# A bias row broadcast as two rounded parts, two products moved to other places in TensorE's order, and one expert's sum moved from TensorE to VectorE

## The chip, the cores and the metric

The kernel runs on one Trainium2 chip, on 8 cores, one batch per core; the cores don't talk to each other. The metric is the device time of one execution in microseconds, which is that of the slowest of the 8 cores. A change of 0.3% (0.21 us) is about what a measurement of this kernel can tell from none.

## The reference

Each core gets one batch of 256 tokens with 128 channels. A modulated layer norm, 12 layers of attention without softmax, a gated residual, a second modulated layer norm and a mixture of 8 experts of which each token keeps two:

```python
mod = (silu(c) @ wmod).reshape(8, 6, 1, -1)          # sa, ca, ga, sb, cb, gb
h = layernorm(x) * (1 + ca) + sa
for i in range(12):                                    # linear attention, 16 heads of 8
    q, k, v = split(h_i @ Wqkv[i].T + bqkv[i])
    y = (q @ k.T * 8 ** -0.5) @ v                      # per head
    h_i = y @ Wproj[i].T + bproj[i] + h_i
x = x + ga * h_12
h = layernorm(x) * (1 + cb) + sb
comb = top-2 of softmax(h @ Wg.T), renormed
for e in range(8):
    a, b = split(h @ W1[e].T + b1[e])
    out += ((a * sigmoid(b)) @ Wo.T + bo) * comb[:, e]
x = x + gb * out
```

## The kernel before

There is no softmax, so the 12 layers are run on 128x128 products and not on the 256 tokens: `k`, `gv`, `m`, `q`, `gq`, `s`, `gs` are 128x128 tiles, and two matrices, `t` and `u` (the running linear map, and it times the Gram matrix of the normed tokens), are kept in PSUM banks (`t_bank`, `u_bank`) to which each layer adds. All engines' work is written out by hand, in the order in which each engine runs it; semaphores (`S[...]`) join them. Nothing is rescheduled: an engine that waits holds everything behind it in its own order.

**Start.** TensorE (PE) first runs 8 products of ones. ScalarE (ACT) issues three small loads from its own queue (`c_mod`, the bias columns, `bkv_rows`), loads the sigmoid table and makes `silu_bc`; PE makes the modulation columns from it; ACT copies them out and then scales the second half of the normed tokens, `w` (L631). PE then runs `rows_mm` (L357): a product of a 128x128 tile of ones with `bkv_rows`, a tile of zeros whose first row holds the k and v biases of layers 0 and 1; it spreads the 256 biases of layer 1 over all partitions. ACT copies that bank to `bkv_sb[:, 1]` (L634). Behind it on PE stand the products of `w` (`ones_g` and the Gram matrix), the layer 0 products, and the two identity products that put the first `t` and `u` into their banks (L385, L387). `rows_bank` is the bank `u_bank`, so the second of them waits for ACT's copy.

**A layer** on PE (L409 on): `m`, then q, gq, k and gv, then `s` and `gs`, then `weights_ahead` (a 256 column product two layers ahead), the four products that close the layer (k, gv, t, u), and `lost_bias(layer + 2)`, a product of one column. Layer 0 does two of these last, for layers 1 and 2. GpSimd (POOL) makes the bias tiles `gv_bias`, `gq_bias`, `u_bias` (L246 on) one layer at a time; VectorE (DVE) adds them while it copies the banks out. For layer 1 DVE makes the gq bias itself (`copy_gq`).

**End.** The second norm and the turned activations `h_hi`, `h_lo` are made around 48 to 53 us. The biases of the experts are put into PSUM ahead of each unit by `bias(n)`, a product of 512 columns in the one-pass format fp32r. A unit is one of 7 experts by one of 2 token halves, 14 units; ACT makes the sigmoid, DVE the gated product `gm` (L953), POOL adds the first six experts' `gm` into `acc`, ten sums of 128x256 (L330). The eighth expert (`TURNED`) is computed turned. In the tail PE turns `acc` and the seventh expert's `gm` into one bank (`gather`, eight transposes for two halves), then runs the products with the output weights, first of the turned expert (`gm_turned`, made by DVE, L1023), then of `acc_t`; DVE adds up the output.

Of the kernel before, what the change touches and what calls it, by code (L numbers as in the profile page):

```python
# [7 lines left out]
P = 128  # L8
# [16 lines left out]
def adaln_attention_moe(nc, x, c_mod, w_layer, b_kv, b_cols, wmod_rest, wg_t, w1_t, b1_sel, wo_t, bo_row, consts, out):  # L25
# [5 lines left out]
    NJ = H // P  # L31
# [12 lines left out]
    BY_ACT = (8, 9, 10, 11, 13)  # L44

    with ExitStack() as ctx:
# [28 lines left out]
        def lost(layer):  # L75
# [21 lines left out]
        bkv_sb, bkv_rows = sb("bkv_sb", [P, L, 2 * P]), sb("bkv_rows", [P, 4 * P])  # L97
        bcol_sb = sb("bcol_sb", [P, 2, L])
# [53 lines left out]
        names = """rows_cleared rows_mm bkv_first_ready wp_in x_in c_mod_in wmod_in bcol_in bkv_rows_in bkv_second_in bkv_third_in bkv_in b1_sel_in b1_cols_in b1_wide_in small_in  # L152
# [12 lines left out]
            hidden_done sig_ready gm_ready acc_step gate_part_done up_part_done sig_turned_ready gm_turned_ready  # L165
# [49 lines left out]
        def _(pool):  # L215
# [21 lines left out]

            nc.gpsimd.memset(head_fill[:], float(HEAD) ** -0.5).then_inc(S["mask_step"], 1)
# [7 lines left out]
            def bias_tiles(layer):  # L246

                if layer == 2:
                    pool.wait_ge(S["bkv_second_in"], 16)
                if layer == 4:  # L250
                    pool.wait_ge(S["bkv_third_in"], 16)
                if layer == 8:
                    pool.wait_ge(S["bkv_in"], 16)
                nc.gpsimd.tensor_scalar(gv_bias[:, layer, :], bkv_sb[:, layer, SECOND], g_col[:], None,  # L254
                                        ALU.mult).then_inc(S["gv_bias_ready"], 1)
                if 1 < layer < LAST:
                    pool.wait_ge(S["bq_ready"], 2 * layer)
# [76 lines left out]
        def _(pe):  # L334
# [21 lines left out]
            pe.wait_ge(S["bkv_rows_in"], 16)  # L356
            mm(rows_bank[:, BOTH], ones[:], bkv_rows[:, 2 * P:4 * P]).then_inc(S["rows_mm"], 1)  # L357
# [28 lines left out]
            pe.wait_ge(S["bkv_first_ready"], 1)  # L386
            mm(u_bank[:, FIRST], ident[:], u0_t[:], stop=False)  # L387
# [21 lines left out]
            for layer in range(L):  # L409
# [44 lines left out]
                if layer + 2 <= LAST:  # L454
                    if layer == 0:
                        pe.wait_ge(S["ahead_ready"], 1)
                    else:
                        pe.wait_ge(S["bq_ready"], 2 * (layer + 1))
                    weights_ahead(layer + 2)
                if layer == 0:  # L460
                    pe.wait_ge(S["u_ready"], 1)
                    next_gv()
# [12 lines left out]
                if layer < LAST:  # L475
# [37 lines left out]
            pe.wait_ge(S["sel_ready"], 1)  # L513
            pe.wait_ge(S["b1_ready"], 1)
# [97 lines left out]
        def _(act):  # L612
# [3 lines left out]
            act.dma_start(bkv_rows[0:1, :], b_kv[0:2].rearrange("(o l) c -> o (l c)", o=1)).then_inc(S["bkv_rows_in"], 16)  # L616

# [15 lines left out]
            act.wait_ge(S["rows_mm"], 1)  # L633
            nc.scalar.activation(bkv_sb[:, 1, :], rows_bank[:, BOTH], ACT.Copy).then_inc(S["bkv_first_ready"], 1)  # L634
# [7 lines left out]
            nc.scalar.activation(beta_mean[:], beta[:], ACT.Copy, scale=1.0 / P).then_inc(S["beta_mean_ready"], 1)  # L642

# [5 lines left out]
            def copy_lost(layer):  # L649

                act.wait_ge(S["lost_done"], max(layer, 2))
# [11 lines left out]
            for layer in range(L):  # L663
# [21 lines left out]
                if layer == 0:  # L685
                    copy_lost(1)
# [6 lines left out]
                if layer + 2 <= LAST:  # L693
# [48 lines left out]
        def _(dve):  # L742
# [116 lines left out]
            nc.vector.tensor_copy(k[:], k_bank[:, FIRST]).then_inc(S["k_ready"], 1)  # L859
            dve.wait_ge(S["gv_done"], 1)  # L860
# [9 lines left out]
            for layer in range(L):  # L870
# [13 lines left out]
                elif layer < LAST:  # L884
# [6 lines left out]
                    if layer == 1:  # L891
                        copy_gq(bq_left[:, 1:2])
                    else:
                        dve.wait_ge(S["gq_bias_ready"], layer - 1)
# [123 lines left out]

            dve.wait_ge(S["b1_cols_in"], 16)
# [64 lines left out]
```

## Time and profile before

| | us |
|---|---|
| runs of the kernel before (3) | median 71.6, 71.4 to 71.64 |
| the profiled execution, whole time | 71.31 |
| its span, slowest core (core 4) | 69.5 |
| spans of the 8 cores | 68.6 to 69.5 |
| PE busy | 65.7 (95%) |
| POOL, DVE, ACT busy | 43.1, 42.0, 37.3 |

The profile is of one execution. Its whole time is 1.8 us above its span, which is start and end outside the records. The busy time of PE is a sum of records that overlap: a matmul in fp32 is recorded as two passes, and the next pass starts before the record of the last one ends. So the pace of PE is read from start to start.

### The profile page before, as it was taken

What the parts mean: (1) busy time and instruction counts of PE and PEld (TensorE: products, weight loads), DVE (VectorE), ACT (ScalarE), POOL (GpSimd) and SP (SyncE); (2) the same over time, 40 slices, a digit from 0 to 9 for tenths busy, and PEclk for the clock granted to TensorE, in tenths of its full rate; (3) what the DMA queues carried; (4) which work ended last, traced back from release to release, by engine and by line L of the source; (5) the groups of instructions that cost most, each with busy time, mean ns of one, the idle gap of its engine ahead of it and who ended that gap; (6) DMA issues with size and microseconds to landing.
All of it is one profiled execution on the core that took longest, in us unless ns stands there. A gap on an engine that the chain in (4) does not pass through costs nothing.

```text
span 69.5 us, 1486 instructions; the slowest of 8 cores (68.6 to 69.5 us)
## 1 busy us (share of the span) xinstructions
PE 65.7 (95%) x459; PEld 60.6 (87%) x459; DVE 42.0 (60%) x162; ACT 37.3 (54%) x119; POOL 43.1 (62%) x79
## 2 busy tenths in 40 slices
PE   3999999999999999999999999999999999999940
PEld 3998999999999999999999999888778787879930
DVE  0074454537282828685766858760795999878260
ACT  0653416344425252868695944794951799847400
POOL 6437080386966395999999997407007939997000
DMA  0897998999999989999730000000000000000002
GB/s 0 211 167 172 323 278 206 251 283 361 389 249 320 300 289 347 276 219 202 224 112 17 0 0 0 0 9 0 0 0 0 5 0 0 0 0 0 9 0 75
DMA packets 5002, 9.20 MB, mean 132 GB/s; under 512 B 1393, under 2 KB 2417, under 8 KB 4738
## 3 DMA queue, kind: packets, MB, share of 16 engines
q1 hardware_dynamic: 4560, 8.89, 45.3%
q10 hardware_dynamic: 434, 0.21, 1.0%
q8 instruction: 4, 0.07, 0.4%
q14 instruction: 4, 0.03, 0.2%
HBM read 8.97 MB, written 0.13 MB: 131 GB/s over the span
## 4 chain that ended last, share of the span: by engine, by line
PE 93%; DVE 2%; issue 1%; POOL 0%; DVEq 0%; POOLq 0%
PE bank L336 92%; PE bank L339 2%; DVE out_sb L1035 1%; DVE base L1029 1%; POOL ones L216 0%; DVEq L1027 0%; POOLq L1077 0%
## 5 line engine op out<-in xcount | busy, mean ns | idle before, releaser
L254 POOL TENSOR_SCALAR gv_bias<-bkv_sb,g_col 128x128 f32<-128x128 f32 x11 | 6.6, 602 | 4.5 <-ACT g_col L638 2.2
L781 DVE SCALAR_TENSOR_TENSOR k<-bkv_sb,bank 128x128 f32<-128x128 f32 x11 | 3.2, 288 | 10.2 <-PE bank L336 10.2
L258 POOL TENSOR_SCALAR gq_bias<-ones_g,bq_left 128x128 f32<-128x128 f32 x9 | 5.4, 602 | 4.8 <-ACT bq_left_mean L654 4.8
L675 ACT ACTIVATE s<-bank 128x128 f32<-128x128 f32 x12 | 3.3, 277 | 9.0 <-PE bank L336 8.9
L261 POOL TENSOR_SCALAR u_bias<-ones_g,beta 128x128 f32<-128x128 f32 x10 | 7.7, 768 | 0.0
L336 PE MATMUL bank<-w_sb,tu 128*128 128x128 f32 x44 | 6.9, 275 | 0.0
L953 DVE SCALAR_TENSOR_TENSOR gm<-bank,kept,sig 128x256 f32<-128x256 f32 x14 | 6.3, 478 | 0.8 <-ACT sig L713 0.8
L336 PE MATMUL bank<-tu,w_sb 128*128 128x128 f32 x42 | 6.7, 277 | 0.0
L336 PE MATMUL bank<-w_sb 128*128 128x256 f32 x22 | 6.6, 381 | 0.0
L713 ACT ACTIVATE sig<-bank 128x256 f32<-128x256 f32 x14 | 5.1, 382 | 2.0 <-PE bank L336 1.9
L646 ACT ACTIVATE w_ahead<-bank 128x256 f32<-128x256 f32 x11 | 4.2, 384 | 3.6 <-PE bank L336 3.6
L336 PEld LDWEIGHTS bank<-w_sb,tu 128*128 128x128 f32 x44 | 6.0, 192 | 0.1
L336 PEld LDWEIGHTS bank<-tu,w_sb 128*128 128x128 f32 x42 | 5.6, 192 | 0.1
L330 POOL TENSOR_TENSOR acc<-acc,gm 128x256 f32<-128x256 f32 x8 | 5.7, 753 | 0.0
L336 PE MATMUL bank<-w_hi,h_hi 128*128 128x512 f32 x14 | 5.6, 401 | 0.0
L336 PE MATMUL bank<-w_lo,h_hi 128*128 128x512 f32 x14 | 5.6, 398 | 0.0
L336 PE MATMUL bank<-gv,k 128*128 128x128 f32 x24 | 5.5, 310 | 0.0
L336 PE MATMUL bank<-w_hi,h_lo 128*128 128x512 f32 x14 | 5.4, 400 | 0.0
L336 PE MATMUL bank<-ones 128*128 128x128 f32 x18 | 4.4, 430 | 1.0 <-POOL ones L216 1.0
L875 DVE TENSOR_TENSOR m<-bank,head_mask 128x128 f32<-128x128 f32 x12 | 3.5, 292 | 2.8 <-PE bank L336 2.8
L652 ACT ACTIVATE bq_left<-bank,bcol_sb 128x1 f32<-128x1 f32 x11 | 2.9, 261 | 4.3 <-PE bank L336 3.9
L291 POOL TENSOR_TENSOR w_lo<-w_sb,w_hi 128x512 fp32r<-128x512 f32 x4 | 5.1, 1269 | 0.0
(208 smaller groups left out, 190.1 us busy)
## 6 DMA issues: line engine op xcount, KB each, us to landing
w_sb<-w_layer SPq DMA_DIRECT2D x11, 320.0 KB, 12.2
w_sb<-w_t SPq DMA_DIRECT2D x2, 1024.0 KB, 18.6
bkv_sb<-b_kv SPq DMA_DIRECT2D x2, 512.0 KB, 12.2
b_wide<-b_sel SPq DMA_DIRECT2D x1, 768.0 KB, 12.0
bkv_sb<-b_kv SPq DMA_DIRECT2D x1, 256.0 KB, 8.9
wmod_sb<-wmod_rest SPq DMA_DIRECT2D x1, 256.0 KB, 20.8
w_sb<-w_layer SPq DMA_DIRECT2D x1, 192.0 KB, 3.2
c_mod_sb<-c_mod ACTq DMA_DIRECT2D x1, 128.5 KB, 3.0
```

The lines of the kernel that those rows point to most:

```text
L254: nc.gpsimd.tensor_scalar(gv_bias[:, layer, :], bkv_sb[:, layer, SECOND], g_col[:], None, ALU.mult).then_inc(S["gv_bias_ready"], 1)
L258: nc.gpsimd.tensor_scalar(gq_bias[:, layer, :], ones_g[:], bq_left[:, layer:layer + 1], None, ALU.mult).then_inc(S["gq_bias_ready"], 1)
L261: nc.gpsimd.tensor_scalar(u_bias[:, layer, :], ones_g[:], beta[:, layer:layer + 1], None, ALU.mult).then_inc(S["u_bias_ready"], 1)
L291: nc.gpsimd.tensor_tensor(w1_lo[:, e, :], w1_sb[:, e, :], f32(w1_hi[:, e, :]), ALU.subtract).then_inc(S["low_by_pool"], 1)
L330: nc.gpsimd.tensor_tensor(acc[:, t], before, gm[:, e, t], ALU.add).then_inc(S["acc_step"], 1)
L336: return nc.tensor.matmul(dst, lhs_t, rhs, start=start, stop=stop, skip_group_check=True)
L646: nc.scalar.activation(w_ahead[:, layer % AHEAD, :], spare_bank[:, BOTH], ACT.Copy).then_inc(S["ahead_ready"], 1)
L675: nc.scalar.activation(s[:], s_bank[:, FIRST], ACT.Copy).then_inc(S["s_ready"], 1)
L713: nc.scalar.activation(sig[:, n % SLOTS, :], slot(n)[:, H:H1], ACT.Sigmoid).then_inc(S["sig_ready"], 1)
L781: nc.vector.scalar_tensor_tensor(out=k[:], in0=bkv_sb[:, layer, FIRST], scalar=1.0 / P, in1=k_bank[:, FIRST], op0=ALU.mult, op1=ALU.add).t ...
L875: nc.vector.tensor_tensor(m[:], m_bank[:, FIRST], head_mask[:], ALU.mult).then_inc(S["m_ready"], 1)
L953: nc.vector.scalar_tensor_tensor(out=gm[:, e, t, :], in0=slot(n)[:, 0:H], scalar=kept[:, t, e:e + 1], in1=sig[:, n % SLOTS, :], op0=ALU.mu ...
```

## The change

The broadcast of layer 1's biases is made by one fp32r product, of a tile of minus ones with a tile that holds the row as two rounded parts: ACT rounds the row to fp32r (`row_hi`, on row 0 and, from a second load, on row 32), DVE writes `row_parts` (row 0: minus the rounded part; row 32: rounded part minus full value). The second load is one more DMA issue on ACT's queue, ahead of its table load. POOL clears the two new tiles. The product stands where the identity product of `u` stood, and that one moves into layer 0, ahead of the gv product. ACT's copy of the bank moves behind its other start work. `lost_bias(2)` moves from layer 0 to layer 1, and DVE makes layer 2's gq bias itself. `bias(4)` moves ahead of the last modulation products, `bias(1)` into its place. The seventh expert's `gm` is added to `acc` by DVE, two sums of 128x256 between the last `gm` and `gm_turned`, and the four transposes of it go.

```diff
+            nc.gpsimd.memset(f32(row_parts[:]), 0.0).then_inc(S["row_parts_built"], 1)
+            nc.gpsimd.memset(f32(minus_ones[:]), -1.0).then_inc(S["row_parts_built"], 1)
             nc.gpsimd.memset(head_fill[:], float(HEAD) ** -0.5).then_inc(S["mask_step"], 1)
...
-                if 1 < layer < LAST:
+                if 2 < layer < LAST:
                     pool.wait_ge(S["bq_ready"], 2 * layer)
                     nc.gpsimd.tensor_scalar(gq_bias[:, layer, :], ones_g[:], bq_left[:, layer:layer + 1], None,
...
             keep_warm(q_bank, UNTIL_W)
-            pe.wait_ge(S["bkv_rows_in"], 16)
-            mm(rows_bank[:, BOTH], ones[:], bkv_rows[:, 2 * P:4 * P]).then_inc(S["rows_mm"], 1)
...
             mm(t_bank[:, FIRST], ident[:], t0_t[:], stop=False)
-            pe.wait_ge(S["bkv_first_ready"], 1)
-            mm(u_bank[:, FIRST], ident[:], u0_t[:], stop=False)
+            pe.wait_ge(S["row_parts_ready"], 1)
+            pe.wait_ge(S["row_parts_built"], 2)
+            mm(rows_bank[:, BOTH], minus_ones[:], row_parts[:]).then_inc(S["rows_mm"], 1)
...
                 if layer == 0:
+                    pe.wait_ge(S["bkv_first_ready"], 1)
+                    mm(u_bank[:, FIRST], ident[:], u0_t[:], stop=False)
                     pe.wait_ge(S["u_ready"], 1)
                     next_gv()
...
-                        if layer == 0:
-                            lost_bias(1)
-                        lost_bias(layer + 2)
+                        if layer == 1:
+                            lost_bias(2)
+                        lost_bias(layer + 2 if layer > 0 else 1)
                 else:
                     pe.wait_ge(S["wp_wide_ready"], 1)
                     mm(a_bank[:, 0:WIDE], s[:], wp_wide[:], start=False).then_inc(S["a_done"], 1)
+                    pe.wait_ge(S["m_ready"], L)
+                    pe.wait_ge(S["sel_ready"], 1)
+                    pe.wait_ge(S["b1_ready"], 1)
+                    bias(4)
...
                 if t == 0:
-                    bias(4)
-            pe.wait_ge(S["xc1_ready"], NT)
-            bias(1)
+                    bias(1)
...
                 for j in range(NJ):
-                    turn(acc_banks[:, t, tokens(j)], acc[:, t, tokens(j)], start=(j == 0), stop=False)
-                for j in range(NJ):
-                    last = turn(acc_banks[:, t, tokens(j)], gm[:, TURNED - 1, t, tokens(j)], start=False)
+                    last = turn(acc_banks[:, t, tokens(j)], acc[:, t, tokens(j)], start=(j == 0))
                 last.then_inc(S["acc_turned"], 1)
...
-            pe.wait_ge(S["acc_step"], (TURNED - 2) * NT)
-            for t in range(NT):
-                pe.wait_ge(S["gm_ready"], UNITS - 1 + t)
+            for t in range(NT):
+                pe.wait_ge(S["acc_whole"], t + 1)
                 gather(t)
...
             act.dma_start(bkv_rows[0:1, :], b_kv[0:2].rearrange("(o l) c -> o (l c)", o=1)).then_inc(S["bkv_rows_in"], 16)
+            act.dma_start(bkv_rows[LOW_ROW:LOW_ROW + 1, 2 * P:4 * P], b_kv[1:2]).then_inc(S["low_row_in"], 16)
...
-            act.wait_ge(S["rows_mm"], 1)
-            nc.scalar.activation(bkv_sb[:, 1, :], rows_bank[:, BOTH], ACT.Copy).then_inc(S["bkv_first_ready"], 1)
+            act.wait_ge(S["bkv_rows_in"], 16)
+            act.wait_ge(S["low_row_in"], 16)
+            nc.scalar.activation(row_hi[:], bkv_rows[0:LOW_ROW + 1, 2 * P:4 * P], ACT.Copy).then_inc(S["row_rounded"], 1)
...
             nc.scalar.activation(beta_mean[:], beta[:], ACT.Copy, scale=1.0 / P).then_inc(S["beta_mean_ready"], 1)
+            act.wait_ge(S["rows_mm"], 1)
+            nc.scalar.activation(bkv_sb[:, 1, :], rows_bank[:, BOTH], ACT.Copy).then_inc(S["bkv_first_ready"], 1)
...
             nc.vector.tensor_copy(k[:], k_bank[:, FIRST]).then_inc(S["k_ready"], 1)
+
+            dve.wait_ge(S["row_rounded"], 1)
+            dve.wait_ge(S["row_parts_built"], 1)
+            nc.vector.scalar_tensor_tensor(out=row_parts[0:LOW_ROW + 1], in0=f32(row_hi[:]),
+                                           scalar=ident[0:LOW_ROW + 1, LOW_ROW:LOW_ROW + 1],
+                                           in1=bkv_rows[0:LOW_ROW + 1, 2 * P:4 * P], op0=ALU.mult,
+                                           op1=ALU.subtract).then_inc(S["row_parts_ready"], 1)
...
+            for t in range(NT):
+                dve.wait_ge(S["acc_step"], (TURNED - 3) * NT + t + 1)
+                dve.wait_ge(S["gm_ready"], UNITS - 1 + t)
+                nc.vector.tensor_tensor(acc[:, t], acc[:, t], gm[:, TURNED - 1, t], ALU.add).then_inc(S["acc_whole"], 1)
             dve.wait_ge(S["b1_cols_in"], 16)
             for j in range(NJ):
                 dve.wait_ge(S["sig_turned_ready"], j + 1)
```

## Rows read from the trace of the kernel before

**Rows 1.** The cores: span and mean granted TensorE clock of each.

```profile
core 2: 69.3 us, clock 1.000
...
core 4: 69.5 us, clock 1.000
```

**Rows 2.** The page's chain that ended last, by engine.

```profile
PE 93%; DVE 2%; issue 1%; POOL 0%; DVEq 0%; POOLq 0%
```

**Rows 3.** Timeline of ACT's start, core 4: start, length, what it is.

```profile
1.71 0.53 ACTq L616 DMA_DIRECT2D bkv_rows<-b_kv  x1
...
2.28 1.28 ACT L619 ACT_TABLE_LOAD   x1 [2.28 <-POOL bkv_rows L218]
...
5.93 0.50 ACT L631 ACTIVATE w<-xc,ones,rstd 128x128 f32<-128x128 f32 x1
```

**Rows 4.** Timeline of PE's start, core 4; x4 are four passes.

```profile
4.62 1.16 PE L336 MATMUL bank<-silu_bc,c_mod_sb 128*128 128x128 f32 x4
...
6.00 1.06 PE L336 MATMUL bank<-bkv_rows,ones 128*128 128x256 f32 x2
6.85 0.81 PE L336 MATMUL bank<-w,ones 128*128 128x128 f32 x4
7.50 0.61 PE L336 MATMUL bank<-w 128*128 128x129 f32 x4
```

**Rows 5.** Timeline of the same stretch on core 5, ACT and PE.

```profile
4.57 0.20 ACT L622 ACTIVATE sig_c<-c_mod_sb 128x1 f32<-128x1 f32 x1 [0.74 <-DMA c_mod_sb<-c_mod]
...
5.26 0.80 PE L336 MATMUL bank<-silu_bc,c_mod_sb 128*128 128x128 f32 x4 [0.42 <-ACT silu_bc L624]
...
7.24 0.61 PE L336 MATMUL bank<-w 128*128 128x129 f32 x4
```

**Rows 6.** Timeline of PE in layers 0 and 1, core 4.

```profile
9.63 0.39 PE L336 MATMUL bank<-u_t,ident 128*128 128x128 f32 x2
9.85 0.43 PE L336 MATMUL bank<-gv,k 128*128 128x128 f32 x2
...
12.89 0.50 PE L336 MATMUL bank<-bcol_sb,w_sb 128*128 128x1 f32 x4
13.26 0.47 PE L336 MATMUL bank<-gv,k 128*128 128x128 f32 x2
...
16.27 0.28 PE L336 MATMUL bank<-bcol_sb,w_sb 128*128 128x1 f32 x2
...
16.51 0.46 PE L336 MATMUL bank<-gv,k 128*128 128x128 f32 x2
```

**Rows 7.** Timeline of the end of attention, core 4, PE and DVE.

```profile
47.67 0.50 PE L336 MATMUL bank<-silu_bc,wmod_sb 128*128 128x1 f32 x4
...
48.21 0.94 PE L336 MATMUL bank<-a,w_t 128*128 128x130 f32 x6
...
50.51 0.41 DVE L930 TENSOR_SCALAR h_hi<-bank,one_cb,mod 128x128 fp32r<-128x128 f32 x1
...
51.07 0.47 PE L336 MATMUL bank<-w_hi,h_hi 128*128 128x512 f32 x1
```

**Rows 8.** Timeline of the tail, core 4: POOL, DVE, PE.

```profile
62.36 1.49 POOL L330 TENSOR_TENSOR acc<-acc,gm 128x256 f32<-128x256 f32 x2
...
63.93 0.88 DVE L1023 SCALAR_TENSOR_TENSOR gm_turned<-bank,b_cols,sig_turned 128x256 f32<-128x256 f32 x2 [0.27 <-PE bank L336]
...
65.76 1.06 PE L336 MATMUL bank<-wo_gain,acc_t 128*128 128x128 f32 x8
```

**Rows 9.** Timeline of the last units and the tail, core 2.

```profile
60.16 0.78 DVE L1007 TENSOR_TENSOR turned_share<-kept,inv 128x2 f32<-128x2 f32 x1
...
64.23 0.86 DVE L1023 SCALAR_TENSOR_TENSOR gm_turned<-bank,b_cols,sig_turned 128x256 f32<-128x256 f32 x2
...
65.81 1.06 PE L336 MATMUL bank<-wo_gain,acc_t 128*128 128x128 f32 x8
```

**Rows 10.** Groups of DVE by line and form: busy us, mean ns, idle.

```profile
L809 DVE TENSOR_TENSOR w_lo<-w_sb,w_hi 128x512 fp32r<-128x512 f32 x4 | 2.8, 700 | 0.0
```

More of the change, by code:

```diff
@@ L44, in adaln_attention_moe @@
     BY_ACT = (8, 9, 10, 11, 13)
+    LOW_ROW = 32
     with ExitStack() as ctx:
@@ L97, in adaln_attention_moe @@
         bkv_sb, bkv_rows = sb("bkv_sb", [P, L, 2 * P]), sb("bkv_rows", [P, 4 * P])
+        row_hi, row_parts = sb("row_hi", [LOW_ROW + 1, 2 * P], F32R), sb("row_parts", [P, 2 * P], F32R)
+        minus_ones = sb("minus_ones", [P, P], F32R)
         bcol_sb = sb("bcol_sb", [P, 2, L])
@@ L150, in adaln_attention_moe @@
         base, out_sb = sb("base", [P, NT, P]), sb("out_sb", [P, NT, P])
-        names = """rows_cleared rows_mm bkv_first_ready wp_in x_in c_mod_in wmod_in bcol_in bkv_rows_in bkv_second_in bkv_third_in bkv_in b1_sel_in b1_cols_in b1_wide_in small_in
+        names = """rows_cleared row_parts_built row_rounded row_parts_ready rows_mm bkv_first_ready low_row_in wp_in x_in c_mod_in wmod_in bcol_in bkv_rows_in bkv_second_in bkv_third_in bkv_in b1_sel_in b1_cols_in b1_wide_in small_in
             out_stored ones_built neg_half_built plus_inv_built fills_built shapes_built mask_step mask_built wide_built
@@ L164, in adaln_attention_moe @@
             parts_cleared sel_ready b1_rounded b1_ready w1_rounded low_by_pool low_by_dve
-            hidden_done sig_ready gm_ready acc_step gate_part_done up_part_done sig_turned_ready gm_turned_ready
+            hidden_done sig_ready gm_ready acc_step acc_whole gate_part_done up_part_done sig_turned_ready gm_turned_ready
             bias_written acc_turned acc_t_ready x1_bo_ready main_mm turned_mm base_ready out_ready""".split()
@@ L457, in _ @@
                     else:
-                        pe.wait_ge(S["bq_ready"], 2 * (layer + 1))
+                        pe.wait_ge(S["bq_ready"], 2 * (layer + 1) if layer > 1 else 2)
                     weights_ahead(layer + 2)
                 if layer == 0:
+                    pe.wait_ge(S["bkv_first_ready"], 1)
+                    mm(u_bank[:, FIRST], ident[:], u0_t[:], stop=False)
                     pe.wait_ge(S["u_ready"], 1)
@@ L512, in _ @@
                 mm(attn_dve[t][:, 0:WIDE], w_t[:, tokens(t)], a[:], start=False).then_inc(S["attn_done"], 1)
-            pe.wait_ge(S["sel_ready"], 1)
-            pe.wait_ge(S["b1_ready"], 1)
             bias(0)
@@ L649, in copy_lost @@
             def copy_lost(layer):
-                act.wait_ge(S["lost_done"], max(layer, 2))
+                act.wait_ge(S["lost_done"], max(layer, 3) if layer > 1 else 1)
                 nc.scalar.activation(bq_left[:, layer:layer + 1], lost(layer), ACT.Identity, scale=-1.0,
@@ L684, in _ @@
                     nc.scalar.activation(w_t[:], wt_bank[:, BOTH], ACT.Copy).then_inc(S["wt_ready"], 1)
-                if layer == 0:
-                    copy_lost(1)
+                if layer < 2:
+                    copy_lost(layer + 1)
                 if layer == LAST - 2:
@@ L692, in _ @@
                     round_weights(2 * (layer - 5))
-                if layer + 2 <= LAST:
+                if 0 < layer <= LAST - 2:
                     copy_lost(layer + 2)
@@ L890, in _ @@
                     dve.wait_ge(S["gq_done"], layer + 1)
-                    if layer == 1:
-                        copy_gq(bq_left[:, 1:2])
+                    if layer < 3:
+                        copy_gq(bq_left[:, layer:layer + 1])
                     else:
-                        dve.wait_ge(S["gq_bias_ready"], layer - 1)
+                        dve.wait_ge(S["gq_bias_ready"], layer - 2)
                         nc.vector.tensor_tensor(gq[:], gq_bank[:, FIRST], gq_bias[:, layer, :],
```

## The prediction

> **What bounds the kernel.** I read the spans of the cores first [rows 1]: the time is that of the slowest core, here core 4 with 69.5, and core 2 is 0.2 behind it. Any gain has to reach every core within a few tenths of the last one, and a loss on any one of these cores counts in full. Next the chain of waits that ended last [rows 2]: 93% of it is PE, so PE's own order sets the end almost everywhere, and the other engines set it only where PE stands still. The question for each edit is therefore whether it takes starts out of PE's order in a stretch where PE has no gap, or fills or makes a gap. I then read the timelines of five stretches that the diff touches, from start to start. The granted clock stands at 1.000, yet in the first microseconds the two passes of a 128 column fp32 product start about 0.24 us apart (four passes of the modulation products and a warm-up product fill 4.62 to 6.00 on core 4) and later 0.11 apart (9.63 to 9.85 for two) [rows 4, 6]. I take these as the two levels, 1.2 and 2.4 GHz. On core 4 the row product itself still took 0.85 from start to start, the next four passes 0.65, so the pace rose around 7.2 us; on core 5 the pace is quick by then [rows 4, 5]. The sums below are made for the profiled execution: span 69.5, whole time 71.31. The median of the runs is 71.6, 0.29 above it.
>
> **The change, part by part.**
>
> *Start.* The row product leaves PE: on core 4 from 6.00 to 6.85, so 0.85 at the low pace, 0.44 at the high one [rows 4]. What is late next? Behind it stand the products of `w`, whose second half needs ACT's `w`, ready at 5.93 + 0.50 = 6.43 [rows 3]. Without the row product PE would have got there at 6.43 too, so even alone the removal would bring only some 0.5, and then ACT would set the pace. But the second row comes with one more DMA issue on ACT's queue, ahead of the table load. The nearest row is the issue before it: 1.71, and the table load follows at 2.28 [rows 3]. Bounds: nothing if the load of `c_mod` were later anyway (core 5, where the sigmoid waited 0.74 for it [rows 5]), 0.57 if it counts in full. On core 4 nothing shows such a wait, so I take 0.5: table load at 2.8, modulation products at 5.1 in place of 4.62. ACT's `w` starts 1.31 after them [rows 3, 4], so at 6.41, and is ready at 6.91. Behind that PE has half of the four `w` passes to run, at least 0.33, at most the whole 0.65 [rows 4]: the Gram products start between 7.24 and 7.56, against 7.50 now. I take 7.5, as a product that starts after a wait is nearer the slow end: a gain of 0, between +0.26 and -0.06. The 0.85 is given back by the DMA issue and by a wait on `w` that the row product had covered. On core 5 the DMA issue hides behind the `c_mod` load, and its Gram products at 7.24 stay. Rounding on ACT (about the 0.50 of its 128x128 form or less) lies between `w` and the next ACT work and is covered by PE's products; `row_parts` on DVE lies in the wait for the first gv product; POOL's two clearings and its later start of the bias tiles are covered, as nobody asks for them before layer 0 ends. If these covers fail, each costs at most its own length, some 0.4. The new fp32r product of 256 columns stands for an identity product of 0.22 [rows 6]; it cannot be longer than that and not shorter than half: gain 0 to 0.11, I take 0.07.
>
> *Layers 0 and 1.* The identity product of `u` goes into layer 0 behind a 256 column product, where PE's starts follow each other without a gap: +0.22 [rows 6]. I find no wait there that would hide it. `lost_bias(2)` leaves layer 0: two of them take 12.89 to 13.26, so 0.185 each [rows 6]. `m` of layer 1 then waits for DVE's gv instead, as it does in layer 1 to 2, where 0.24 lie between the start of one lost product and `m` [rows 6]; that leaves a gain of 0.37 - 0.24 = 0.13. In layer 1 it comes back: two products need 0.37 where 0.24 lay, +0.13. Sum with the start's 0.07: -0.07 + 0.22 - 0.13 + 0.13 = +0.15, between 0 (all of it hidden) and +0.22. DVE's own gq bias for layer 2 costs no more than the add it replaces, and POOL is not asked earlier.
>
> *End of attention.* `bias(4)` goes into the gap in front of 48.21: the four passes from 47.67 record 0.50, so some 0.2 of wait are left, the length of the product [rows 7]. `bias(1)` leaves the place ahead of the first hidden product, but that one starts at 51.07, behind `h_hi`, which DVE ends at 50.92 [rows 7]. So PE waits there with or without it: 0, at most 0.05 either way.
>
> *Tail.* Four of eight transposes go: 4 x 0.11 = 0.44 of PE at the pace of [rows 6]. In their place DVE adds two 128x256 tiles ahead of `gm_turned`. Price of one, start to start: 0.35, half of the 0.70 of a 128x512 sum of the same kind [rows 10]; the two `gm_turned` themselves are 0.39 apart [rows 9], which is the upper bound. So `gm_turned` comes 0.70 later wherever DVE has no gap in front of it. How much of that PE feels: from the start of the first `gm_turned` to that of the last products lie at least its 0.48, a handover of 0.15 (50.92 to 51.07 [rows 7]) and eight passes of 0.11, together 1.51. On core 2: 64.23 + 1.51 = 65.74 against 65.81 [rows 9]: 0.07 of slack, so the tail gets 0.70 - 0.07 = 0.63 longer, by bounds 0.5 to 0.7. On core 4 DVE has a gap of 0.27 there, and slack is 65.76 - 63.93 - 1.51 = 0.32. The second sum waits for POOL's last, 62.36 + 1.49 = 63.85 [rows 8], so the first `gm_turned` starts about 64.4 in place of 63.93: +0.47 - 0.32 = +0.15.
>
> Why do the two cores differ? On core 2 a tiny product of two tiles in SBUF took 0.78 [rows 9], as long as one of POOL's sums [rows 8], and everything on DVE behind it is that late. Five of the eight cores (0, 2, 3, 5, 6) show this, three (1, 4, 7) don't. The Trainium skill, SBUF — State Buffer, section "Who interferes with whom", says that a VectorE instruction with two SBUF inputs and a GpSimd one that reads SBUF shut each other out for a whole instruction, whoever starts first. The 0.78 agrees. By that rule the first new sum on core 4 must also stand behind POOL's last one, and its tail gives the +0.15 above; without it the first sum would be done before, the second would start at 63.95 and end with the tail near +0.05.
>
> *Sum.* Core 2: 69.3 + 0 + 0.15 + 0.63 = 70.1. Core 4: 69.5 + 0 + 0.15 + 0.15 = 69.8. The slowest core is then one of core 2's kind, 70.1 against 69.5: +0.6 by the profile, +0.5 if the start gives something back. On the runs' median, 71.6, that is 72.1; on the profiled execution 71.9. I forecast 72.05.
>
> **Rivals.**
>
> *A. The late cores are all of core 4's kind.* Which kind a core is hangs on a few hundredths at 60.16. If no core near the end is of core 2's kind, the tail costs 0.15 and the layers 0.15, less what the start gives: 71.6 + 0.2 = 71.8, no change that can be told. For it: core 4, the slowest, is of that kind. Against: five of eight are not, and one late one is enough. Chance 0.19.
>
> *B. The row product at the low pace on a core with a late load.* On core 4 it takes 2.88 from the modulation products to the Gram products at the late pace [rows 4]. Were core 5, which starts them at 5.26, as late in pace, it would reach 5.26 + 2.88 = 8.14 in place of 7.24 [rows 5]; changed, `w` sets it at 5.26 + 1.31 + 0.50 + 0.5 = 7.6. Such a core would gain 0.5 where it sets the time, and the sum is 71.6 - 0.5 + 0.15 + 0.15 = 71.4, faster. It decides when the pace rises after about 6.5 on a core whose load is late, and that core is of core 4's kind in the tail. For it: the median lies 0.29 above the profiled execution, in which late load and late pace don't meet. Against: the tail gives 0.6 back on five of eight cores. Chance 0.15.
>
> *C. The pace rises later.* PE stands still for 0.5 between warm-up and modulation products. If the higher level comes later for it, each microsecond that it is later costs half of one: for 1 us, 72.05 + 0.5 = 72.5. Against: core 5 stood still for 0.42 there, and was quick afterwards [rows 5]. Chance 0.08.
>
> **How the numbers follow.** The forecast has 0.58, A 0.19, B 0.15, C 0.08. The forecast's own range is 71.8 to 72.4: its lower end takes 0.26 from the start, the upper the larger price of the sums and of the layers. The range for 8 in 10 reaches to A and to B's edge: 71.45 to 72.45. Slower by over 0.3% (0.21 us, about what a measurement can tell): the forecast, C and a little of A's spread less the forecast's low edge, 0.65; within: A and edges, 0.20; faster: B, 0.15.
>
> **What would show it.** Right: ACT's table load near 2.8 and PE idle before the modulation products; Gram products near 7.5 on the late cores and `w` as what ends the wait in front of the ones products; `m` of layer 2 some 0.15 later against `m` of layer 0; on cores with a long L1007 two sums behind each other ahead of `gm_turned`, PE waiting for it behind the transposes, and the last products 0.6 later against the first hidden product. Wrong: a table load that did not move, sums that start before the last `gm`, or PE without a gap in the tail.

## The result, and the profile after

The changed kernel is slower: ratio of its time to that of the kernel before 1.0086, 95% interval [1.0049, 1.0123], 20 runs of each. The medians are 72.45 us (71.58 to 73.55) against 71.77 (70.93 to 72.88); 9 of the changed kernel's 20, more than 1.5% above its fastest, are in the medians and left out of the ratio, and those of the kernel before likewise. The profiled execution took 71.69 against 71.31.

The view of the cores, kernel after, answers to [rows 1]:

```profile
core 6: 70.0 us, clock 1.000
```

The page's chain that ended last, by engine, kernel after, answers to [rows 2]:

```profile
PE 84%; DVE 8%; issue 3%; ACT 1%; POOL 0%; DVEq 0%; POOLq 0%
```

PE's share of the chain has gone from 93% to 84%, and DVE's from 2% to 8%: the end now hangs at more places on DVE. Where, a table by stage shows. Each stage is measured from start to start on every core, in the timelines of PE. The Gram products are those of `w` with itself; the first hidden product is the first of the experts (`w_hi,h_hi`); the last products are those of `acc_t`. From the Gram products on, the cores agree within a stage to 0.07 or better, so a stage is a much sharper measure than a whole time.

| stage | before | after | predicted |
|---|---|---|---|
| ACT's table load starts | 2.28 to 2.34 | 2.56 to 2.62 | about 2.8 |
| Gram products start (8 cores) | 6.74 to 7.50 | 6.80 to 7.51 | no change |
| Gram to `m` of layer 0 | 2.35 | 2.32 | -0.07 |
| `m` of layer 0 to `m` of layer 2 | 6.66 | 6.91 | +0.22 |
| `m` of layer 2 to the first hidden product | 34.57 | 34.46 | 0 |
| hidden product to last products, cores with a short `turned_share` | 14.70 | 14.89 | +0.15 |
| the same, cores with a long one | 14.74 to 14.79 | 15.40 to 15.44 | +0.63 |

So the loss is in the tail, on the five cores (now 0, 2, 4, 5, 6) whose `turned_share` is long. The rest sums to little: core 6 had its Gram products 0.15 earlier than core 4 before, then the stages up to the first hidden product cost 0.12, and the tail takes 15.40 in place of 14.69; that is 0.68, of which 0.18 comes back behind the last products, at the output, so that the spans differ by 0.5.

*Start.* The timeline of ACT, POOL and DVE, core 0, kernel after; it answers to [rows 3]:

```profile
2.29 0.24 ACTq L620 DMA_DIRECT2D bkv_rows<-b_kv  x1
2.56 1.28 ACT L623 ACT_TABLE_LOAD   x1 [2.56 <-issue]
...
5.78 0.31 POOL L241 MEMSET row_parts<- 128x256 f32 x1
5.86 0.49 ACT L635 ACTIVATE w<-xc,ones,rstd 128x128 f32<-128x128 f32 x1
5.86 0.45 DVE L764 TENSOR_SCALAR w<-xc,rstd 128x128 f32<-128x128 f32 x1 [0.61 <-POOL rstd L234]
```

PE on the same core; it answers to [rows 4, 5]:

```profile
4.84 0.85 PE L341 MATMUL bank<-silu_bc,c_mod_sb 128*128 128x128 f32 x4
...
6.45 0.68 PE L341 MATMUL bank<-w,ones 128*128 128x128 f32 x4 [0.54 <-DVE w L764]
6.97 0.61 PE L341 MATMUL bank<-w 128*128 128x129 f32 x4
```

The row product is gone, and PE stands still for 0.54 in its place. The issue took 0.24, not 0.5. And what ends PE's wait is not ACT's `w` but DVE's, on six of the eight cores (not on 5 and 6): DVE's `w` takes 0.44 to 0.45, where it took 0.28 to 0.29 on every core before, and POOL's clearing of `row_parts`, one of the two that the change adds, runs beside it. On core 6, the slowest, PE waits for neither; its four `ones` passes run at the low pace, 0.89 from 6.46 to 7.35.

*Layers.* PE in layers 0 and 1, core 6, kernel after; it answers to [rows 6]:

```profile
9.40 0.36 PE L341 MATMUL bank<-row_parts,minus_ones 128*128 128x256 f32 x1
9.67 0.46 PE L341 MATMUL bank<-gv,k 128*128 128x128 f32 x2
...
11.64 0.38 PE L341 MATMUL bank<-u_t,ident 128*128 128x128 f32 x2
...
13.22 0.46 PE L341 MATMUL bank<-gv,k 128*128 128x128 f32 x2
...
16.58 0.47 PE L341 MATMUL bank<-gv,k 128*128 128x128 f32 x2
```

The three `m` (`gv,k`) are 3.55 and 3.36 apart, against 3.41 and 3.25 [rows 6]. But the stage behind them has become shorter, which no step of the prediction had. The period of layer 3 was 3.40 before and is 3.20; the others stand at 3.15 to 3.20. The timeline of DVE, kernel before, core 4, shows a stop in front of the sum that makes `tu`, ended by nothing that the profile shows:

```profile
19.45 0.29 DVE L797 TENSOR_TENSOR tu<-bank,beta_mean 128x128 f32<-128x128 f32 x1
19.93 0.29 DVE L803 TENSOR_TENSOR tu<-bank,u_bias 128x128 f32<-128x128 f32 x1 [0.19 <-issue]
```

and DVE of the kernel after, core 6, at the same place, shows none: the two now start 0.23 apart, not 0.48.

```profile
19.56 0.29 DVE L804 TENSOR_TENSOR tu<-bank,beta_mean 128x128 f32<-128x128 f32 x1
19.79 0.29 DVE L810 TENSOR_TENSOR tu<-bank,u_bias 128x128 f32<-128x128 f32 x1
```

*End of attention*, core 6, PE and DVE; it answers to [rows 7]. `bias(4)` now stands in front of the first of these lines, and PE still waits for `h_hi`:

```profile
47.83 0.50 PE L341 MATMUL bank<-silu_bc,wmod_sb 128*128 128x1 f32 x4
...
50.48 0.41 DVE L944 TENSOR_SCALAR h_hi<-bank,one_cb,mod 128x128 fp32r<-128x128 f32 x1
...
51.04 0.47 PE L341 MATMUL bank<-w_hi,h_hi 128*128 128x512 f32 x1
```

*Tail*, core 6, a long `turned_share`; it answers to [rows 9]:

```profile
60.14 0.77 DVE L1021 TENSOR_TENSOR turned_share<-kept,inv 128x2 f32<-128x2 f32 x1
...
63.15 0.73 DVE L1030 SCALAR_TENSOR_TENSOR x_bo<-bo_gain,bo_share,x 128x128 f32<-128x128 f32 x1
...
64.19 0.74 DVE L1036 TENSOR_TENSOR acc<-acc,gm 128x256 f32<-128x256 f32 x2
...
64.66 0.77 PE L344 MATMUL bank<-ident,acc 128*128 128x128 f32 x4 [0.53 <-DVE acc L1036]
64.86 0.86 DVE L1041 SCALAR_TENSOR_TENSOR gm_turned<-bank,b_cols,sig_turned 128x256 f32<-128x256 f32 x2
...
66.44 1.05 PE L341 MATMUL bank<-wo_gain,acc_t 128*128 128x128 f32 x8
```

and core 1, a short one; it answers to [rows 8]:

```profile
57.91 5.74 POOL L335 TENSOR_TENSOR acc<-acc,gm 128x256 f32<-128x256 f32 x8
59.98 0.15 DVE L1021 TENSOR_TENSOR turned_share<-kept,inv 128x2 f32<-128x2 f32 x1
...
62.71 0.34 DVE L1030 SCALAR_TENSOR_TENSOR x_bo<-bo_gain,bo_share,x 128x128 f32<-128x128 f32 x1
...
63.41 0.87 DVE L1036 TENSOR_TENSOR acc<-acc,gm 128x256 f32<-128x256 f32 x2
...
64.19 0.86 DVE L1041 SCALAR_TENSOR_TENSOR gm_turned<-bank,b_cols,sig_turned 128x256 f32<-128x256 f32 x2
...
65.78 1.06 PE L341 MATMUL bank<-wo_gain,acc_t 128*128 128x128 f32 x8
```

On core 6 two sums, 0.335 apart, push `gm_turned` 0.67 back, and PE waits 0.53 for the transposes' input. On core 1 the two sums stand in the gap that was there, but the first takes 0.53 (the second 0.41): it starts at 63.41, while POOL's last sum runs until 63.65. `turned_share` is not the only wait on the late cores: the two `x_bo` behind it, each with two inputs in SBUF as well, take 0.81 and 0.73 on core 6, and 0.34 each on core 1. The five late cores show all three long, the three others all three short.

### The profile page after: what moved, and what is told of

It reads as the page before. It is cut to its first block, busy times and chain, and to the rows that moved or that the text cites. A ratio compares the mean times of both kernels' runs of the same rounds, so it can differ in the third digit from the quotient of the medians.

```text
span 70.0 us, 1485 instructions; the slowest of 8 cores (68.9 to 70.0 us)
## 1 busy us (share of the span) xinstructions
PE 65.7 (94%) x454; PEld 59.9 (86%) x454; DVE 44.3 (63%) x165; ACT 37.5 (54%) x120; POOL 42.8 (61%) x80
## 4 chain that ended last, share of the span: by engine, by line
PE 84%; DVE 8%; issue 3%; ACT 1%; POOL 0%; DVEq 0%; POOLq 0%
PE bank L341 83%; DVE gm L967 3%; PE bank L344 1%; DVE x_bo L1030 1%; DVE turned_share L1021 1%; DVE out_sb L1053 1%; ACT bank L732 1%; DVE base L1047 1%; DVE acc L1036 0%; ACT sig L720 0%; POOL ones L219 0%; DVE bo_share L1020 0%; DVEq L1045 0%; POOLq L1095 0%
## 5 line engine op out<-in xcount | busy, mean ns | idle before, releaser
L263 POOL TENSOR_SCALAR gq_bias<-ones_g,bq_left 128x128 f32<-128x128 f32 x8 | 4.8, 600 | 4.3 <-ACT bq_left_mean L661 4.3
```

## The experiments

The theory to be tested: the loss is the tail's two sums on DVE, large only on cores whose `turned_share` waited for POOL; start and layers sum to nothing that can be told, the start because what was won on PE is held back by what stands ahead of `w`. Rivals: the loss comes from the start or the layers; or the tail costs by its transposes and handover and not by DVE's lateness.

**The tail edit alone, in the kernel before.**

```diff
+                    last = turn(acc_banks[:, t, tokens(j)], acc[:, t, tokens(j)], start=(j == 0))
-            pe.wait_ge(S["acc_step"], (TURNED - 2) * NT)
-                pe.wait_ge(S["gm_ready"], UNITS - 1 + t)
+                pe.wait_ge(S["acc_whole"], t + 1)
+                nc.vector.tensor_tensor(acc[:, t], acc[:, t], gm[:, TURNED - 1, t], ALU.add).then_inc(S["acc_whole"], 1)
```

> The kernel before with the tail edit alone: the seventh expert added by VectorE ahead of gm_turned, its four transposes gone. Theory (the two sums stand in VectorE's order where it has no gap): from the first hidden product to the last products 15.4 us on cores whose turned_share takes 0.78 and 14.9 on the others, against 14.75 and 14.70 before; everything ahead of it as before (gram to first m 2.35, first m to third m 6.66); time 0.4 to 0.7 us above the kernel before. Rival (the loss comes from the start and the layers, the tail gives its 0.44 of TensorE back): 14.3 to 14.5 in the tail and a time 0.2 to 0.4 below the kernel before.

Measured: ratio 1.0093 [1.0071, 1.0115]. The tail takes 15.41 to 15.44 on six cores and 14.89 to 14.90 on the two with a short share; every other stage is that of the kernel before (6.66; 34.55 to 34.58). The tail alone gives the whole loss.

**The changed kernel with the tail of before**: the same lines the other way round.

> The changed kernel with the tail of the kernel before. Theory (tail is the loss): tail 14.70 to 14.79 as before, layers still first m to third m 6.91, third m to first hidden product 34.46; start to gram no later than 7.5; so a time within 0.2 us of the kernel before. Rival (start and layers are the loss): the time stays 0.4 to 0.7 us above the kernel before.

Measured: ratio 1.0004 [0.9984, 1.0023]; the layers as in the changed kernel (2.32; 6.91; 34.45), the tail 14.68 to 14.77 on seven cores. All the rest of the change together, with the stop on DVE that it does away with, is worth nothing that can be measured.

**The changed kernel with `turned_share` moved behind `gm_turned`**, where POOL's sums have ended:

```diff
-            noted(nc.vector.tensor_tensor(turned_share[:], kept[:, :, TURNED], inv[:], ALU.mult))
...
+            noted(nc.vector.tensor_tensor(turned_share[:], kept[:, :, TURNED], inv[:], ALU.mult))
+            after_noted()
             dve.wait_ge(S["x1_bo_ready"], NT)
```

> The changed kernel with one line moved: turned_share, a product of two 2-element tiles in SBUF, is made by VectorE behind gm_turned, where VectorE waits, in place of between the gated products. Theory (that this instruction meets one of GpSimd's sums and waits a whole one of 0.72 decides whether VectorE has a gap ahead of the new sums): no core has a tail of 15.4, all have 14.9; time 0.3 to 0.5 us below the changed kernel, 0.1 to 0.4 above the kernel before. Rival (the next product of two SBUF tiles, x1_bo, waits in its place): the long tails of 15.4 stay on about half of the cores, and the time is that of the changed kernel.

Measured: ratio 1.0026 [1.0006, 1.0045]. DVE and PE on core 5:

```profile
63.34 0.88 DVE L1035 TENSOR_TENSOR acc<-acc,gm 128x256 f32<-128x256 f32 x2
...
64.93 0.14 DVE L1043 TENSOR_TENSOR turned_share<-kept,inv 128x2 f32<-128x2 f32 x1
...
65.73 1.06 PE L341 MATMUL bank<-wo_gain,acc_t 128*128 128x128 f32 x8
```

The tiny product takes 0.14 and the tail 14.87 to 14.92 on all eight cores. The two `x_bo` are now short on all of them too, 0.34 to 0.37, so the rival falls: in these profiles they are long only on cores where `turned_share` is. Whether that one wait alone, without theirs, would cost the new tail as much is not shown. By the measured ratios, about two thirds of the loss (0.0086 to 0.0026) came with the long `turned_share`, which the tail of before could take without harm (14.74 against 14.70) and the new one can't.

**An attempt at the best of both**: start of the changed kernel, layers and tail of before, and the second row's load issued behind `silu_bc`, so that it doesn't hold the table load.

```diff
-            act.dma_start(bkv_rows[LOW_ROW:LOW_ROW + 1, 2 * P:4 * P], b_kv[1:2]).then_inc(S["low_row_in"], 16)
...
                                  scale=sig_c[:]).then_inc(S["silu_ready"], 1)
+            act.dma_start(bkv_rows[LOW_ROW:LOW_ROW + 1, 2 * P:4 * P], b_kv[1:2]).then_inc(S["low_row_in"], 16)
```

> What the stages point to: the row as two rounded parts with the moved bias products, but with the tail and the layers of the kernel before; the second row's load issued behind silu_bc, the row's bank in the unused half of the bank of u so that the identity product of u stays ahead of layer 0, GpSimd's two clearings behind the head mask, ScalarE's w ahead of its two modulation columns, turned_share behind gm_turned. Theory: table load back at 2.28 to 2.34, gram 0.3 to 0.5 us earlier on the latest core (7.0 to 7.2), gram to first m 2.4, first m to third m 6.66, tail 14.70 on all cores; time 0.3 to 0.6 us below the kernel before. Rival (the start is bound by the late load of the modulation columns or by TensorE's pace, whatever is taken out): gram stays at 7.5 on the latest core and the time is that of the kernel before within 0.2.

Measured: ratio 1.0885 [1.083, 1.094], a clear miss. `row_hi` on ACT starts at 9.74 to 12.41 on the eight cores, after waits of 3.66 to 5.98 for its row.

**The late issue alone, in the changed kernel**, the same diff:

> The changed kernel with one line moved: the second row's load is issued behind silu_bc on ScalarE's queue, not ahead of the table load. Theory (the issue holds ScalarE for 0.28 and costs the start only on cores whose load of the modulation columns is early): table load at 2.28 to 2.34 in place of 2.56 to 2.62, modulation products at 4.62 on the earliest cores in place of 4.85, ones products up to 0.2 earlier there; layers and tail as in the changed kernel. Rival (the issue was hidden): modulation products at 4.85 or later as in the changed kernel.

Measured: 77.89 in one run, against 71.14. As the theory says, the table load is back at 2.30: what held it was the issue. But the load, 1 KB issued at 4.47, lands far later than the one issued at 2.29, which the theory did not see; the weights' loads run at that time, but that they are what holds it is not shown. ACT on the slowest core, 7:

```profile
11.55 0.42 ACT L639 ACTIVATE row_hi<-bkv_rows 33x256 fp32r<-33x256 f32 x1 [5.11 <-DMA bkv_rows<-b_kv]
```

and PE there:

```profile
12.18 0.80 PE L341 MATMUL bank<-bkv_rows,ones_g 128*128 128x128 f32 x2 [3.50 <-ACT ones_g L641]
12.77 0.63 PE L341 MATMUL bank<-u_t,w_sb 128*128 128x128 f32 x2
...
17.68 0.63 PE L341 MATMUL bank<-w_sb,tu 128*128 128x128 f32 x2
18.10 0.46 PE L341 MATMUL bank<-w_ahead,s 128*128 128x128 f32 x2
18.41 0.39 PE L341 MATMUL bank<-w_ahead,gs 128*128 128x128 f32 x2
```

The wait is not the whole price. After a wait of 3.50 the products are 0.43 apart, which is the lower of the two levels, and reach 0.22 again only behind 18.10; the view of the cores gives 0.955 as the mean granted clock of that core. On core 6, where PE stood for 1.55, the passes were quick at once.

**Only the identity product of `u` moved into layer 0**, in the kernel before.

```diff
-            pe.wait_ge(S["bkv_first_ready"], 1)
-            mm(u_bank[:, FIRST], ident[:], u0_t[:], stop=False)
...
                 if layer == 0:
+                    pe.wait_ge(S["bkv_first_ready"], 1)
+                    mm(u_bank[:, FIRST], ident[:], u0_t[:], stop=False)
                     pe.wait_ge(S["u_ready"], 1)
```

> The kernel before with the identity product of u alone moved into layer 0. Theory (no wait hides it there): gram to first m 2.30 to 2.35, first m to second m 3.55 to 3.65 in place of 3.41, 0.14 to 0.22 of it lost for good. Rival (it fills a wait): 3.41 as before, and the whole 0.1 to 0.2 of the start is gained.

Measured, on the cores whose loads weren't late: 2.32 in place of 2.35, and 6.91 in place of 6.66. It is +0.25 in the layers and -0.03 at the start. Taking the product away brings so little because `m` then waits for DVE's copy of gv: on core 3 that copy ends at 8.72, and `m` starts at 8.87. The run's own time, 73.12 against 71.14, is that of core 0 (71.4), where the modulation products began at 5.69, which the edit doesn't touch.

**Only `lost_bias(2)` moved, with DVE's own gq bias for layer 2**, in the kernel before.

```diff
-                        if layer == 0:
-                            lost_bias(1)
-                        lost_bias(layer + 2)
+                        if layer == 1:
+                            lost_bias(2)
+                        lost_bias(layer + 2 if layer > 0 else 1)
...
-                    if layer == 1:
-                        copy_gq(bq_left[:, 1:2])
+                    if layer < 3:
+                        copy_gq(bq_left[:, layer:layer + 1])
```

> The kernel before with the one-column product for layer 2 alone moved from layer 0 to layer 1, and VectorE's own gq bias for layer 2. Theory (it only changes the layer that pays): first m to second m 0.1 shorter, second to third 0.1 longer, third to fourth 0.05 longer by the longer gq copy; net 0 to +0.05. Rival (it fills a wait in layer 1): second to third m 3.25 as before and a net gain of 0.1.

Measured: 71.09 against 71.14, one run. The `m` of layers 0 to 4, core 3:

```profile
9.83 0.43 PE L336 MATMUL bank<-gv,k 128*128 128x128 f32 x2
...
13.12 0.46 PE L336 MATMUL bank<-gv,k 128*128 128x128 f32 x2
...
16.48 0.47 PE L336 MATMUL bank<-gv,k 128*128 128x128 f32 x2
...
19.67 0.46 PE L336 MATMUL bank<-gv,k 128*128 128x128 f32 x2
...
22.88 0.46 PE L336 MATMUL bank<-gv,k 128*128 128x128 f32 x2
```

Periods 3.29, 3.36, 3.19, 3.21 against 3.41, 3.25, 3.15, 3.40: -0.12, +0.11, +0.04, and DVE's stop gone. Of these edits DVE sees the gq bias of its own (0.35 in place of 0.29) and one wait less.

**One tiny instruction more on DVE**, a memset of 128x2 that nobody reads, ahead of the first gv copy of the kernel before.

```diff
+            nc.vector.memset(spare[:], 0.0)
             dve.wait_ge(S["gv_done"], 1)
             nc.vector.tensor_copy(gv[:]
```

> The kernel before with one more VectorE instruction, the clearing of a 128x2 tile that nobody reads, ahead of the first gv copy. In the kernel before the third to the fourth m takes 0.25 longer than the fourth to the fifth, with VectorE standing still for 0.2 ahead of a copy of u without a wait that the profile shows; in the changed kernel, which has one more VectorE instruction ahead of the layers, that is gone. Theory (the stop belongs to a place in VectorE's instruction stream and moves with the number of instructions ahead of it): third to fourth m 3.15 to 3.20 in place of 3.40. Rival (it belongs to that copy or to its data): 3.40 stays.

Measured: 70.81 against 71.14, one run; the period of layer 3 is 3.19 to 3.20 on all eight cores, and from there on to the tail nothing else moves. DVE on core 3, the two sums that were 0.50 apart there (0.48 on core 4):

```profile
18.77 0.29 DVE L798 TENSOR_TENSOR tu<-bank,beta_mean 128x128 f32<-128x128 f32 x1
19.00 0.29 DVE L804 TENSOR_TENSOR tu<-bank,u_bias 128x128 f32<-128x128 f32 x1
```

So the stop is not tied to that sum, its data or the waits of its layer: it goes when one instruction more stands ahead of it in DVE's stream. That it only moves to another place, as the theory has it, is not shown; the trace has no such stop anywhere.

**Four more.** First the changed kernel with the second row's load on SyncE's queue, early:

```diff
+            sp.wait_ge(S["rows_cleared"], 1)
+            sp.dma_start(bkv_rows[LOW_ROW:LOW_ROW + 1, 2 * P:4 * P], b_kv[1:2]).then_inc(S["low_row_in"], 16)
             sp.dma_start(w_sb[:, 0, 3 * P:5 * P], w_layer[0, :, 3 * P:5 * P]).then_inc(S["wp_in"], 16)
...
-            act.dma_start(bkv_rows[LOW_ROW:LOW_ROW + 1, 2 * P:4 * P], b_kv[1:2]).then_inc(S["low_row_in"], 16)
```

> The changed kernel, with the second row's load issued on SyncE's queue ahead of the second load of layer 0's weights instead of on ScalarE's. Theory (the start's gain is held back by what stands on ScalarE ahead of the table load, and the load must only be issued early): table load back at 2.28, the row landed before 6.4, Gram products 0.25 to 0.3 earlier than in the changed kernel on the cores whose loads are early (6.5 to 7.2), other stages as in the changed kernel (6.91; 34.46; 15.4 on the cores with a long share): ratio to the kernel before 1.004 to 1.006. Rival (the issue is free and the load of c_mod or ScalarE's w sets the start): Gram products where the changed kernel has them, ratio 1.009.

Measured: ratio 1.0147 [1.0086, 1.0208]. The theory's part on the issue falls for the cores that count. The table load is back at 2.28, but the Gram products start between 6.74 and 7.63. On core 6 the timeline shows why:

```profile
4.66 0.20 ACT L627 ACTIVATE sig_c<-c_mod_sb 128x1 f32<-128x1 f32 x1 [0.88 <-DMA c_mod_sb<-c_mod]
...
6.40 0.45 DVE L765 TENSOR_SCALAR w<-xc,rstd 128x128 f32<-128x128 f32 x1 [0.61 <-POOL rstd L236]
...
6.99 0.68 PE L343 MATMUL bank<-w,ones 128*128 128x128 f32 x4 [0.71 <-DVE w L765]
```

With the table early, ACT waits 0.88 for `c_mod`; the norm's `rstd` and DVE's `w` then set PE. On core 3, the slowest, the low pace lasted:

```profile
9.77 0.63 PE L343 MATMUL bank<-w_sb,u_t 128*128 128x128 f32 x2
10.19 0.53 PE L343 MATMUL bank<-bkv_rows,ones_g 128*128 128x128 f32 x2
10.56 0.39 PE L343 MATMUL bank<-u_t,w_sb 128*128 128x128 f32 x2
```

From Gram to `m` took 3.57 there in place of 2.32. That is the prediction's rival C, seen on one core of one execution. That this kernel is slower than the changed one is not shown: its interval reaches down to 1.0086, that of the changed one up to 1.0123. Nor is it shown to be faster, as the theory had it.

Second, a new attempt at the best of both: start of the changed kernel with that early load, POOL's clearings later, `w` ahead of two small ACT copies, the identity product of `u` back ahead of layer 0 (the row product in the other half of the bank), layers and tail of before, `turned_share` moved.

```diff
+        mod_bank, ones_g_bank, gram_bank, rows_bank = gq_bank, m_bank, spare_bank, u_bank[:, 2 * P:4 * P]
...
+            mm(rows_bank[:, BOTH], minus_ones[:], row_parts[:])
+            mm(u_bank[:, FIRST], ident[:], u0_t[:], stop=False).then_inc(S["rows_mm"], 1)
```

> The changed kernel's start and its order of bias(4) and bias(1), with the layers' products and the tail of the kernel before; the second row's load on SyncE's queue, the row product in the second half of the bank so that the identity product of u need not wait for ScalarE's copy, GpSimd's two clearings later, w ahead of the two small copies on ScalarE, and the tiny product of the turned expert's share behind the last gm. Theory: Gram products 0.3 to 0.5 earlier than in the kernel before, first to third m 6.66, no stop of VectorE in the fourth layer (-0.2, as one instruction more stands ahead of it), tail 14.70 on all cores: 0.5 to 0.9 us less than before, ratio 0.987 to 0.993. Rival (the start is set by the loads that come last, whatever the order behind them): ratio 0.996 to 0.998, from the fourth layer alone.

Measured: ratio 0.9996 [0.995, 1.0041], not faster. In its profiled execution (70.64, longest span 68.8) the stages are what was hoped for: DVE's `w` takes 0.28 to 0.29 again with the clearings out of its way, Gram products 6.32 to 7.15, layers 6.61 to 6.62 on seven cores, tail 14.68 to 14.72 on six. One thing that ate it is Gram to `m`, 2.47 to 2.80, as two products stand where one stood. The rest is not shown: the profiled execution is the fastest of 12, whose median is 71.52, and the stages of the others are not on record.

Third and fourth, the tiny memset again, over more runs, alone and with `turned_share` moved (both diffs are above).

> The kernel before with one tiny memset more on VectorE, ahead of the first copy of gv; timed. If the stop of 0.2 us of the fourth layer's period is a thing of every execution and every core: ratio 0.997, and no other stage moves. If it was only in the profiled executions: ratio 1.000.

> The kernel before with the tiny memset and with the tiny product of the turned expert's share moved behind the last gm. If the share's long wait costs the tail of the kernel before 0.05 to 0.08 on its late cores: ratio 0.996, 0.05 us below the run with the memset alone. If the tail of the kernel before has slack for it: equal to the run with the memset alone, 0.997.

Measured: 0.9956 [0.9929, 0.9984] and 0.9965 [0.9928, 1.0002]. The stop is not one of profiled executions only, and one instruction that does nothing makes the kernel before faster by some 0.3 us (0.2 by the stage); that is the only version here shown to beat both kernels. Moving `turned_share` takes the tail to 14.68 to 14.72 on all cores but can't be told from nothing in the time.

The profiled executions of these two took 72.93 and 72.76, and in each one core is some 2 us longer than the median of the others. ACT and PE on core 5 of the second:

```profile
5.12 0.20 ACT L623 ACTIVATE sig_c<-c_mod_sb 128x1 f32<-128x1 f32 x1 [1.27 <-DMA c_mod_sb<-c_mod]
...
5.80 1.23 PE L337 MATMUL bank<-silu_bc,c_mod_sb 128*128 128x128 f32 x4 [0.97 <-ACT silu_bc L625]
...
8.95 1.02 PE L337 MATMUL bank<-w 128*128 128x129 f32 x4
```

The load of `c_mod` is late, PE stands still for 0.97, and from the modulation products to the Gram products it takes 3.15 at the low pace; on core 0 of the first it is 1.24 and 3.15, and core 0 of the run with `u` alone shows the same 3.15. That is the meeting of a late load and the low pace which the prediction's rival B is about, in the start of the kernel before.

## Why the prediction was right, and where it missed

Slower by a tail that DVE lengthens on most cores, and nothing from the start: that came as forecast, and the first three experiments show it for the tail. The sums around it are partly luck. The measured ratio, put on the 71.6 of the runs shown, gives 72.2 against 72.05. The terms one by one:

- *Tail, long share*: 0.63 predicted (0.70 less 0.07 of slack), 0.61 to 0.70 measured by the table (0.66 on the mean). One sum takes 0.335 from start to start, by the estimate 0.35 [rows 10]. Two small errors nearly cancel: the sums push by 0.67, not 0.70, but from the first `gm_turned` to the last products it takes 1.58 (core 6: 64.86 to 66.44), where 1.51 had been counted, and core 2 before stood at that same 1.58, so the 0.07 of slack was none. The three long instructions that make DVE late there were taken for one. *Short share*: 0.15 predicted, 0.19 measured.
- The Trainium skill, SBUF — State Buffer, section "Who interferes with whom", on which the reading of the long `turned_share` rested: the third experiment agrees with it, 0.14 where POOL's sums are over. Where they run, `turned_share` takes 0.77 to 0.78 on five cores of the changed kernel, and 0.15 on three; what decides between the two is not shown. But the wait was not whole for every instruction with two inputs: on core 1 the first new sum ran 0.24 of its time beside POOL's last one and took 0.53, not 0.41.
- *Start*: net 0, right by luck, as two terms were wrong and made up for each other. The step "I take 0.5" for the DMA issue failed: it is 0.24, and the table load is 0.28 late. The nearest row, the issue ahead of it to the same tile, has 0.53 [rows 3]; the second one took less than half of that. And "POOL's two clearings ... are covered" failed: nobody waits for them, yet DVE's `w` takes 0.15 longer beside one, and PE waits for that `w` on six cores. What PE waits for had been said to be ACT's `w`.
- *Also at the start*, what the ninth experiment corrects: the issue was not what gave the gain back on the cores with late loads. With it gone, the load of `c_mod`, and the norm, take its place.
- *Layers*: +0.22 predicted for `u`, 0.25 measured; -0.13 and +0.13 for the lost products, -0.12 and +0.11; the row product against the identity product -0.07, measured -0.03, the same as with no product there at all, as `m` then waits for DVE's gv (a wait that the prediction had not). "DVE's own gq bias costs no more than the add it replaces" missed by 0.05 (0.35 against 0.29, and PE felt it). The 0.20 of DVE's stop that went away was in no step; with it the stages from Gram to hidden product come to +0.11, for a predicted +0.15. That is luck: without it they would come to +0.31.
- *End of attention*: 0 predicted, and what is left of the stage behind the terms above is 0.04.

Of the rivals, A (no late core with a long share) had five of eight cores against it again; B would have shown as earlier Gram products on the late cores; they start at 7.35 and 7.51, where the latest before were at 7.46 and 7.50. The late load at the low pace that B rests on is real, 8.84 to 9.22 for the Gram products in three longer executions of the kernel before with small edits; what the change would do there was not profiled. C was not in the changed kernel's profile, but is real (the ninth run).

Open: what DVE's stop is; and why the changed kernel's runs reach from 71.58 to 73.55. Those of the kernel before reach as far, 70.93 to 72.88, so the change did not bring it. A late `c_mod` at the low pace, as in the profiles above, would be enough for some 2 us, but none of the changed kernel's longer executions was profiled.

## What to carry to other kernels

When work moves from the bounding engine to another one, ask not how busy that engine is, but how late it is on the worst core at that very place: the kernel before hid a lateness of 0.6 us, which DVE has on some cores and not on others, under PE's transposes, and the change took the cover away. A product that fills a wait is not a cost, and what is saved by removing it is only the distance to the next thing that comes late; count the waits behind it (a load, a norm, a clearing beside it) before the product. When two kernels differ by 0.2 in a layer that no edit touches, look at the stops that nothing ends.

## What the runs showed of the hardware

- One instruction more ahead of it removes a stop of some 0.2 on DVE, which no semaphore that the profile shows ends and which all eight cores have: layer period 3.40 to 3.20, ratio 0.9956 [0.9929, 0.9984]. With one wait fewer and DVE's own gq bias it was gone too.
- While POOL's sums run, a product of two 128x2 tiles on DVE took 0.77 to 0.78 or 0.15, and one of 128x128 tiles (`x_bo`) 0.73 to 0.82 or 0.34 to 0.36, on different cores of one execution.
- A memset of 128x256 on POOL lengthens the scaling of a 128x128 tile on DVE (`w`) from 0.29 to 0.44 on all eight cores; where the clearing came later, among other edits, `w` took 0.28 to 0.29 again.
- The same 1 KB load is there before 6.3 when issued at 2.29 and let `row_hi` start only at 9.7 to 13.3 when issued at 4.12 to 4.62, while the weights' loads run.
- A wait of 3.50 on PE was followed by some 6 us at the lower clock level (granted clock 0.50 from 12 to 18 us), one of 1.55 by none.
